# A four-stage sequence kernel on eight cores, with every engine's stages issued in another order

**Trace summary.** The page is one execution under the profiler, slowest core; times in us unless marked ns, Lnnn a source line. Parts: engine busy times, 40 slices in busy tenths (PEclk is TensorE's granted clock), DMA queues, the critical chain, the costliest instruction groups (busy, mean ns, idle before and its releaser), DMA issues.

```text
span 247.8 us, 4427 instructions; the slowest of 8 cores (240.1 to 247.8 us)
## 1 busy us (share of the span) xinstructions
PE 215.4 (87%) x1479; PEld 179.7 (73%) x1479; DVE 177.3 (72%) x481; ACT 121.4 (49%) x347; POOL 83.9 (34%) x96
## 2 busy tenths in 40 slices
PE   0356899999699999999999999999999786978784
PEld 0344667678479889778788777889798576968673
DVE  2329591588476586897699999596959978379593
ACT  0256389387204430847636477334868756240041
POOL 7124300050210454163230495227844613320032
PEclk9999797699979999999999999997999999799999
DMA  4395591000760012031021000050000000000001
GB/s 102 97 231 185 143 208 45 0 0 17 185 169 3 0 52 78 1 95 34 1 77 54 22 3 0 0 172 0 3 3 0 0 3 1 1 0 3 0 3 42
DMA packets 10390, 12.59 MB, mean 51 GB/s; under 512 B 3456, under 2 KB 6464, under 8 KB 10048
## 3 DMA queue, kind: packets, MB, share of 16 engines
q1 hardware_dynamic: 9184, 12.24, 18.8%
q10 hardware_dynamic: 1184, 0.08, 0.3%
HBM read 11.98 MB, written 0.33 MB: 50 GB/s over the span
## 4 chain that ended last, share of the span: by engine, by line
PE 64%; DMA 12%; DVE 12%; ACT 4%; issue 3%; POOL 2%; ACTq 1%; DVEq 0%; POOLq 0%
PE bank L1519 6%; PE bank L1611 6%; PE bank L1623 6%; DMA CW<-in_L_attn_a_conv_w_dram 6%; PE bank L1558 5%; PE bank L1470 5%; PE bank L1555 4%; DMA rows<-decay_rows 4%; PE bank L1655 3%; PE bank L1540 3%; PE bank L1560 3%; DMA decay_rows<-ROWS 3%; PE bank L1480 3%; PE bank L1645 2%; PE bank L1587 2%
## 5 line engine op out<-in xcount | busy, mean ns | idle before, releaser
L479 POOL TENSOR_TENSOR WX<-XN,DWT 128x512 f32<-128x512 f32 x8 | 8.4, 1048 | 51.4 <-ACT XN L1143 38.5
L785 DVE TENSOR_TENSOR_SCAN ES<-rows,MK 128x512 f32<-128x512 f32 x16 | 19.4, 1212 | 7.3 <-DMA rows<-decay_rows 7.3
L711 DVE SCALAR_TENSOR_TENSOR XC<-XR,CW,XC 128x256 f32<-128x256 f32 x48 | 23.1, 545 | 0.2 <-ACT XC L1112 0.2
L1655 PE MATMUL bank<-reg,G 128*128 128x128 f32 x128 | 18.1, 307 | 2.4 <-ACT reg L1232 2.4
L1655 PEld LDWEIGHTS bank<-reg,G 128*128 128x128 f32 x128 | 17.4, 221 | 3.2 <-issue 3.1
L1663 PE MATMUL bank<-MK 128*128 128x128 f32 x130 | 16.1, 279 | 3.6 <-DVE reg L874 1.0
L1663 PEld LDWEIGHTS bank<-MK 128*128 128x128 f32 x130 | 15.0, 192 | 4.5 <-DVE reg L874 1.2
L1188 ACT ACTIVATE reg<-bank,B 128x256 f32<-128x256 f32 x32 | 14.1, 474 | 7.2 <-PE bank L1611 7.2
L1470 PE MATMUL bank<-UT,WBC 128*128 128x256 f32 x64 | 17.4, 418 | 0.0
L1555 PE MATMUL bank<-XC,SKIP 128*128 128x128 f32 x64 | 14.8, 315 | 2.1 <-DVE GB L836 2.1
L1611 PE MATMUL bank<-reg,W 128*128 128x256 f32 x64 | 15.2, 386 | 0.5 <-ACT reg L1181 0.5
(11 more groups left out here) (191 smaller groups left out, 519.1 us busy)
## 6 DMA issues: line engine op xcount, KB each, us to landing
rows<-decay_rows SPq DMA_DIRECT2D x16, 256.0 KB, 5.0
rows<-decay_rows SPq DMA_DIRECT2D x16, 128.0 KB, 4.5
X<-in_tokens_dram SPq DMA_DIRECT2D x4, 256.0 KB, 12.0
G<-in_dft_dram SPq DMA_DIRECT2D x1, 1024.0 KB, 9.0
rows<-in_idft_dram SPq DMA_DIRECT2D x1, 1024.0 KB, 4.8
reg<-in_pos_dram SPq DMA_DIRECT2D x1, 512.0 KB, 8.6
W<-in_L_attn_a_mlp_w_dram SPq DMA_DIRECT2D x2, 256.0 KB, 6.5
WI<-in_L_attn_a_W_in_dram SPq DMA_DIRECT2D x1, 322.0 KB, 6.0
```

The costliest lines, as they stand in the source:

```text
L711: ins = dve.scalar_tensor_tensor(out=dst, in0=XR[:, u, m, k:k + PT], scalar=CW[:, m, k:k + 1], in1=dst, op0=ALU.mult, op1=ALU.add)
L785: dve.tensor_tensor_scan(ES[:, :, :].rearrange("p h t -> p (h t)"), DAR[:, c % 4, :], IDENT4, 0.0, ALU.mult, ALU.add).then_inc(es_ready, 1)
L1655: mm = pe.matmul(DFT_B[e][:, r, g * P:(g + 1) * P], G[:, e, h, g, r, :], N3[:, 2 * h + e, :], start=(h + g + r == 0), stop=(h + g + r == 3))
```

**Timings so far.**

- median of 3 runs: 249.24 us (247.18 to 250.92)
- the profiled execution's own time: 249.57 us
- its span, slowest core (core 7): 247.8 us (cores 240.1 to 247.8)
- mean granted TensorE clock, core 7: 0.959
- busy: PE, PEld: 215.4 us (87%), 179.7 us (73%)
- busy: DVE, ACT, POOL: 177.3 us (72%), 121.4 us (49%), 83.9 us (34%)
- chain that ended last: PE 64%, DMA 12%, DVE 12%, ACT 4%

**Reference program.**

```python
x = x + mamba_block(layernorm(x))     # in-projection, causal conv of 4 taps, silu, SSM scan with
                                      # 4 heads of 64 and state 64, gate, rmsnorm, out-projection,
                                      # then rmsnorm and an MLP of 512 (silu) with a residual
x = x + mxfp6_linear(layernorm(x))    # activations and weight quantised in blocks of 32,
                                      # out = xd @ wd.T + bias
x = x + long_conv(layernorm(x))       # filter = gelu(pos @ W1 + b1) @ W2 + b2, causal
                                      # convolution over the sequence by FFT
x = x + mxfp6_linear(layernorm(x))
```

**Change tried.** It gives new values to the constants that say in which slot a stage stands, on TensorE, ScalarE, VectorE and GpSimd. No instruction, buffer, semaphore or fill (`keep_warm`) changes. Constants with one number move a whole family of chunks or pairs; a tuple has one slot for each block.

```diff
--- before.py
+++ after.py
@@ -266,82 +266,82 @@
 
 
         STEP, LAST_SLOT = 8, 29 * 8
-        PE_STATE = 5
-        PE_SCAN = 3
+        PE_STATE = 7
+        PE_SCAN = 5
         PE_BC = -24
-        PE_XTURN = -10
-        PE_G = -10
+        PE_XTURN = -9
+        PE_G = -9
         PE_Z = -13
-        PE_X = -30
-        PE_SUMS = (1, 7, 16)
-        PE_F1 = (0, 0, 1, 5)
-        PE_F2 = (3, 18, 18, 19)
-        PE_FILTER = (30, 30, 30, 32, 35, 36, 37, 38)
-        PE_FFN = (94, 125, 169, 208)
-        PE_DOWN1 = (66, 103, 152, 187)
-        PE_DFT0 = (122, 159, 189, 218)
-        PE_DFT1 = (122, 161, 209, 220)
-        PE_SS = (41, 77, 115, 158)
-        PE_TURN = (52, 95, 134, 168)
-        PE_QUANT = (92, 122, 166, 204)
-        PE_UP0 = (61, 98, 136, 181)
-        PE_UP1 = (65, 99, 145, 181)
-        PE_DOWN0 = (65, 102, 147, 183)
-        PE_ROWS = (41, 84, 112, 158)
-        PE_WEIGHT = 49
-        ACT_XN = -5
+        PE_X = -31
+        PE_SUMS = (1, 5, 13)
+        PE_F1 = (0, 1, 10, 1)
+        PE_F2 = (7, 22, 24, 24)
+        PE_FILTER = (29, 34, 35, 36, 37, 37, 37, 37)
+        PE_FFN = (93, 127, 164, 201)
+        PE_DOWN1 = (63, 107, 139, 178)
+        PE_DFT0 = (119, 161, 182, 207)
+        PE_DFT1 = (120, 161, 201, 217)
+        PE_SS = (40, 83, 111, 141)
+        PE_TURN = (60, 97, 127, 164)
+        PE_QUANT = (90, 123, 163, 183)
+        PE_UP0 = (61, 97, 131, 168)
+        PE_UP1 = (62, 101, 133, 169)
+        PE_DOWN0 = (62, 103, 137, 169)
+        PE_ROWS = (45, 78, 107, 143)
+        PE_WEIGHT = 52
+        ACT_XN = -6
         ACT_BN = -5
         ACT_SQ = 28
         ACT_SX = -10
-        ACT_RAW = -28
-        ACT_SZ = -6
-        ACT_SBC = -13
-        ACT_GROUP = (9, 19, 19)
-        ACT_GELU = (1, 6, 11, 14)
-        ACT_WEIGHT = 61
-        ACT_TURN = (60, 98, 124, 173)
-        ACT_N3 = (117, 162, 190, 220)
-        ACT_HAT = (69, 110, 145, 190)
-        ACT_VAR2 = (78, 121, 161, 192)
-        ACT_VAR3 = (114, 135, 189, 215)
-        ACT_NORM = (52, 97, 122, 172)
-        ACT_UP0 = (62, 99, 129, 178)
-        ACT_UP1 = (66, 106, 134, 178)
-        ACT_MS = (44, 95, 118, 163)
-        ACT_QUANT = (95, 120, 169, 209)
+        ACT_RAW = -29
+        ACT_SZ = -8
+        ACT_SBC = -17
+        ACT_GROUP = (5, 13, 19)
+        ACT_GELU = (0, 6, 16, 17)
+        ACT_WEIGHT = 60
+        ACT_TURN = (59, 97, 129, 173)
+        ACT_N3 = (118, 151, 191, 218)
+        ACT_HAT = (68, 117, 148, 186)
+        ACT_VAR2 = (100, 123, 151, 190)
+        ACT_VAR3 = (113, 147, 185, 200)
+        ACT_NORM = (51, 93, 124, 165)
+        ACT_UP0 = (64, 98, 133, 184)
+        ACT_UP1 = (64, 104, 135, 184)
+        ACT_MS = (46, 91, 118, 164)
+        ACT_QUANT = (92, 120, 164, 191)
         DVE_CARRY = 2
-        DVE_DECAYS = -15
+        DVE_DECAYS = -16
         DVE_CTE = -8
         DVE_GATED = 2
-        DVE_WEIGH = -12
-        DVE_CONVX = -21
-        DVE_GROUP = (0, 0, 17)
-        DVE_FB = (4, 14, 15, 20)
-        DVE_WEIGHTS = (24, 27)
-        DVE_FFN = (94, 122, 156, 178)
-        DVE_LN3 = (102, 136, 167, 178)
-        DVE_SELECT = (96, 132, 167, 209)
-        DVE_GATE = (41, 81, 113, 145)
-        DVE_HROWS = (41, 86, 114, 145)
-        DVE_QA = (70, 109, 145, 172)
-        DVE_QB = (76, 110, 151, 172)
-        DVE_NORM = (41, 88, 115, 153)
-        DVE_CONV0 = (116, 153, 209, 222)
-        DVE_CONV1 = (139, 160, 212, 230)
-        DVE_MLP = (62, 101, 142, 168)
-        POOL_IN = -14
-        POOL_BIAS = (25, 28, 37, 57)
-        POOL_PAIRS = (20, 98, 134)
-        POOL_GATE = (34, 67, 104, 149)
-        POOL_NORM = (42, 74, 110, 170)
-        POOL_MLP = (59, 89, 123, 172)
-        POOL_LN3 = (103, 134, 179, 222)
-        POOL_FFN = (59, 108, 134, 204)
-        POOL_ROOT2 = (92, 119, 178, 200)
-        POOL_QUANT = (69, 106, 150, 199)
-        DVE_VF = (27, 28, 28, 35)
-        ACT_FEVEN = (27, 28, 38, 38)
-        ACT_EVEN = (120, 163, 218, 229)
+        DVE_WEIGH = -13
+        DVE_CONVX = -22
+        DVE_GROUP = (0, 0, 23)
+        DVE_FB = (3, 16, 18, 24)
+        DVE_WEIGHTS = (21, 14)
+        DVE_FFN = (92, 126, 154, 190)
+        DVE_LN3 = (99, 135, 154, 200)
+        DVE_SELECT = (93, 131, 158, 209)
+        DVE_GATE = (36, 81, 109, 141)
+        DVE_HROWS = (40, 82, 115, 145)
+        DVE_QA = (68, 108, 143, 179)
+        DVE_QB = (69, 108, 150, 186)
+        DVE_NORM = (40, 87, 116, 151)
+        DVE_CONV0 = (127, 159, 206, 209)
+        DVE_CONV1 = (135, 161, 207, 216)
+        DVE_MLP = (58, 103, 135, 162)
+        POOL_IN = -15
+        POOL_BIAS = (23, 33, 38, 41)
+        POOL_PAIRS = (29, 99, 151)
+        POOL_GATE = (41, 67, 114, 167)
+        POOL_NORM = (44, 79, 118, 176)
+        POOL_MLP = (56, 84, 135, 182)
+        POOL_LN3 = (105, 154, 183, 196)
+        POOL_FFN = (60, 126, 158, 185)
+        POOL_ROOT2 = (89, 128, 167, 191)
+        POOL_QUANT = (77, 115, 167, 189)
+        DVE_VF = (27, 30, 32, 34)
+        ACT_FEVEN = (32, 35, 37, 40)
+        ACT_EVEN = (124, 161, 204, 220)
 
         def chunk(t, first, c0):
```

**After the run.** The edit cost 0.79% of the run time.

The changed kernel took 249.86 us (median of 18 runs), the kernel before 247.75 us in as many runs. The ratio is 1.0079, with a 95% interval of 1.0042 to 1.0116: slower by some 2 us. The clock granted to TensorE isn't what made the change slower: over the runs behind the ratios and all cores it averaged 0.982 with the change, and 0.971 to 0.973 for the kernel before as run beside the first five experiments.

What follows compares the result with a forecast made beforehand. TensorE was taken as the limit from about 75 to 184 us, VectorE close behind. 249.2 - 1.5 (decay rows) - 0.9 (tail) + 0.6 (VectorE held up) = 247.4 us, range 243.6 to 251.2.

Steps and rivals of the forecast that it cites:

- a new order can only recover TensorE's idle time: Whole kernel: no instruction goes away, so reordering only recovers TensorE's idle time or shortens the last block's chain.
- The term for the loop: Loop ahead of the tail: 1.5 us gained at the second decay rows, 0.6 us charged for VectorE held up.
- The gain at the decay rows: Second group of decay rows: earlier sums and transpose, two Gelus filling ScalarE's 1.24 us idle; 1.5 us gained.
- The 2.06 us: TensorE's idle time ahead of the scan after the second decay rows; 1.5 us of it counted as gain.
- The gain in the tail: Tail: block 2's first FFN matmul (1.06 us) fills TensorE's wait ahead of block 3's hn transpose; 0.9 us gained.
- VectorE's stall: Block 0's variance2 behind block 1's first SiLUs on ScalarE holds VectorE's FFN output about 4 us; 0.6 us charged.
- The strongest way to the slower side: VectorE, nearly full, hands the 4 us to TensorE's scans, with nothing gained at the decay rows: 252.3 us.

Runs made afterwards that it cites:

- the first five experiments: Kernel before with new tail 0.9944, with new block tables 1.0541; changed kernel with early tables back 1.0140, four TensorE constants back 1.0012, TensorE's whole order back 1.0479.
- all six experiments: The first five experiments, and the changed kernel with project_z alone back behind the scan: 248.1 to 272.0 us in six runs, too scattered for a ratio.

**Why the prediction was wrong.**

The forecast was 247.4 us, faster than the 249.2 us it started from; measured were 249.86 us against 247.75, slower by 0.79% (interval 0.42% to 1.16%). The direction was wrong. That the time lies in the forecast's range (243.6 to 251.2) is in part luck: the 249.2 us came from three runs and lie 1.5 us above the median of eighteen. The measured ratio on 249.2 us gives 251.2, the edge of the range.

**The main cause.** TensorE is the engine that sets the time up to about 185 us, and in the new order it waits in places where it didn't before: from the start of the loop to block 2's MLP output it stands idle for 3.2 us on average over the cores, for 1.5 before. The wait that was traced from end to end is at block 0. Its out-projection on TensorE (`rows_out`) feeds VectorE, and VectorE feeds ScalarE's `mean_squares`; behind that, in ScalarE's order, stands `silu_bc`, and TensorE's `project_z` needs it. Two scans used to lie between `rows_out` and `project_z`, now none, and TensorE waits 0.4 us. Three more waits are new: 0.5 us for VectorE's gate, behind a multiply that took 1.26 us instead of 0.41 beside GpSimd; 0.3 us for GpSimd's quantised rows; 0.2 us at a transpose. Between 70 and 185 us TensorE had lost 0.5 us in all before.

Four constants of TensorE were put back: `project_z` behind the scan, `rows_out` of block 0 ahead of it, and block 0's quantised transpose and ffn later. With all else left changed, the kernel ran at 1.0012 of the time before instead of 1.0079, 1.7 of the 2 us (0.4 to 2.9 by the two intervals). So these four places carry most of the difference, as far as the intervals allow. The four waits went; 0.4 us of the block's detour stayed, at a scan; and the wait ahead of the filter's second matmul, 0.99 us on average, nearly went too. Which of the four places gives how much isn't shown. The new order of the loop as a whole costs 3.3 us (the kernel before with only the changed tail ran at 0.9944), so about half of its cost has this cause; the other half stays with the order of the loop and isn't divided further.

**The step that failed: "a new order can only recover TensorE's idle time".** The forecast took new waits of TensorE for impossible but for one stall of VectorE, for which it charged 0.6 us because TensorE had enough queued work. It read the new order for the decay rows and for that stall only. Work behind a wait on the same engine can't be done early, so what is queued is no cover when it stands behind the stage that waits. The term for the loop was 1.5 us gained and 0.6 lost; the two traces show 3.9 us lost there.

**The gain at the decay rows (1.5 us): missed.** The forecast had the decay sums and the transpose earlier on TensorE and two Gelus in the 1.24 us for which ScalarE waited ahead of its copy of the rows. The transpose did go out earlier, and that idle time did vanish. But two more table loads of 1283 ns each had been put ahead of the copy: `silu_bc` now stands between the exponentials and the last Gelus, and the exponential and logarithm of the step sizes between the first two Gelus, which makes 13 loads for 11. The Trainium skill, in "ScalarE: Activation LUTs", section "What ACT_TABLE_LOAD costs", gives some 1283 ns for every set; the trace agrees to the ns. The operation behind a load starts 1.29 us after the load does (51.70 and 52.99 us in the changed kernel). The second copy of rows came 34.4 us after the first on average, against 33.3 before. The 2.06 us that the forecast meant to recover were those of the slowest core; over the eight cores that wait averaged 1.0 us, and two cores had none. And it only moved: 1.0 us ahead of a scan before, 0.99 us ahead of the filter's second matmul after, because VectorE's bias for the filter now stands behind the decays.

**The gain in the tail (0.9 us): less than half of it by the step named.** With the tail's new order alone the kernel was faster by 1.4 us (ratio 0.9944), and the stretch from block 2's MLP output to the fold of the spectra, ahead of the inverse DFT, shrank by 2.0. Putting block 2's ffn in front of block 3's transpose took the wait of 1.49 us away, but gave only some 0.4 us at block 3's MLP output (19.2 to 18.8 us on cores at full clock). The other 1.5 us came with the clock: before, it was at half for part of the time between 200 and 220 us on all eight cores, and in the new order on none. That wasn't in the forecast, so that the tail returned more than forecast is luck.

**VectorE's stall (4 us of stall, 0.6 charged): smaller.** The forecast had ScalarE's squares of block 0 behind block 1's SiLUs and so the root late for VectorE's ffn output. VectorE's waits from 100 to 185 us in the changed kernel, core 1, show that output waiting once for the root:

```profile
DVE X L932 <- POOL rs L494: 1.8, 1, 1.8
```

The stall exists and is 1.8 us, not 4. It ends at 152.9 us, and TensorE's next wait comes only at 178.5 us. The strongest way to the slower side that the forecast named, this stall handed on to the scans, isn't what happened.

**What to carry to other kernels.**

In a program whose engines each run a fixed order, a change of order has to be read pair by pair: for each stage of the busiest engine, follow what it needs through the other engines' orders, with what stands ahead of it there, and count the busy engine's work between the two ends. The orders of the engines belong together: taking one engine's or one group's order from one schedule and the rest from another cost 4.8% and 5.4% here, several times what separates the two schedules. And functions of another table set moved in between those of one set on ScalarE add table loads, here two of 1.28 us, also where they fill idle time.

**What was unexpected of the hardware.**

The granted clock moved with the order. From 200 to 220 us it was whole on all cores in the traces of the change and of all six experiments, and halved for part of the time on all eight cores of the kernel before. In the loop it fell now and then at other places, as near 130 us on six cores with the four constants back, on one core before and on none with the whole change; what decides this isn't settled by these runs.

VectorE's scan of decays took 1.21 to 1.23 us in eleven of sixteen cases on core 1 of the changed kernel, and 1.43 to 2.12 us in the other five. Each of those five began while an operation of GpSimd on tiles in SBUF was under way. One pair (start us, us):

```profile
95.38 1.27 POOL L560 TENSOR_TENSOR X<-X,B 128x512 f32<-128x512 f32 x1
95.68 2.04 DVE L785 TENSOR_TENSOR_SCAN ES<-rows,MK 128x512 f32<-128x512 f32 x1
...
105.80 1.23 DVE L785 TENSOR_TENSOR_SCAN ES<-rows,MK 128x512 f32<-128x512 f32 x1
```

The first scan ends 1.07 us after GpSimd is done. In the kernel before it was GpSimd that took longer in such a meeting, 2.56 us for 1.04, while the scan kept its 1.21. The new order shifted such meetings: the sixteen scans took 22.5 us for 19.4, the convolutions 20.5 for 23.1. One of them, at the multiply of 1.26 us ahead of a gate, stands ahead of TensorE's new wait of 0.5 us. The Trainium skill, in "SBUF — State Buffer", section "SBUF: two separate sides", describes a pair of ports that VectorE and GpSimd share and hold for a whole instruction; this pair of rows agrees with that.
